# A fused decoder layer on eight cores: first chunks loaded whole, constants with x, a smaller scale table, shuffles moved, and a second V in high and low parts

### Which function is being tuned?

```python
# x, ctx: [8, 128, 256]; 16 heads of 128; codes w [256, 2048] (wo [2048, 256]); one scale for 32 rows and a column
def mxfp4_matmul(x, codes, scales):
    return x @ (codes * repeat(scales, 32, axis=0))

# 1. attention
n = layernorm(x)
q, k, v = (mxfp4_matmul(n, w[c], s[c]) + b[c] for c in "qkv")          # 16 heads
attn = softmax(q @ k.T / sqrt(128)) @ v
x = x + mxfp4_matmul(attn, wo, so) + bo
# 2. a recurrence over the 128 positions (WKV), k = layernorm(x), v = ctx
x = x + wkv(time_decay, time_first, layernorm(x), ctx)
# 3. a shared expert and 7 routed experts, the top 3 by gate, H = 256
n = layernorm(x)
x = x + ffn_shared(n) + sum(w_e * ffn_e(n) for e in range(7))          # ffn: silu(n@w1) * (n@wg) @ w2
```

### What was edited?

- x and the constants come in one load (`first`, 128 x (256 + constants)); the constants' own load and semaphore are gone, and with them the waits on it.
- The scale table comes in 64 rows instead of 128 (both halves held the same); its rounded copy is written to the lower 64 partitions, the remainder to the upper 64.
- The first two chunks are loaded whole, as all others.
- On the vector engine the maximum of group 0 and the scaling of K of group 1 come ahead of the two shuffles for V of group 1.
- SPLIT is 2: V of group 3 is, like V of group 2, in high and low parts; its high part is on ScalarE at the head of group 3, its low part on GpSimd between the multiplies of O of group 2 and O of group 3. Ahead of the second layer norm GpSimd makes one and a half low parts of experts instead of two, and between the recurrence's products and the third rstd two and a half instead of two.
- TensorE starts V of group 0 (first half of the contraction) ahead of the scores of group 0 and ends it behind them.
- 7 instead of 9 products keep TensorE warm at the start.

```diff
@@ -40,8 +40,6 @@
 
 ACT_QUERIES = 3
 
-HALVED = 2
-
 HS = 3
 STAGE = 18
 RING = 8
@@ -51,13 +49,12 @@
 
-SPLIT = 1
-SPLIT_GROUP = 2
+SPLIT = 2
 DOWNS = 2
 FIRST_SPLIT = EXP - 2 * DOWNS
 UP_AT, DOWN_AT = (0, 1, 2, 3, 5, 6, 8, 9), (4, 7, 10, 11)
 HIGH_G3, HIGH_KEYS, HIGH_X3 = 1, 4, 7
-LOW_X2, LOW_Y = 2, 4
+LOW_X2, LOW_Y = 1, 4
 
@@ -66,7 +63,7 @@
 
 EXPERTS_VECTOR = "h1 h2 h3 h4 h5 L4 h6 h7 L5 L6 L7".split()
 
-WARM_START, WARM_X2, WARM_OWN, WARM_REC = 9, 8, 1, 2
+WARM_START, WARM_X2, WARM_OWN, WARM_REC = 7, 8, 1, 2
 EPS = 1e-5
 SPREAD_0, SPREAD_1 = 3 * SCALE_ROWS, len(SPREADS) * SCALE_ROWS
 SCALE = float(DH) ** -0.5
@@ -98,7 +95,7 @@
     return DOWN_AT[e // 2]
 
-def decoder_layer(nc, x_in, scales_in, consts, rows, shuf_in, ctx_in, weights, out):
+def decoder_layer(nc, x_in, scales_in, rows, shuf_in, ctx_in, weights, out):
     with ExitStack() as stack:
         def sb(name, shape, dt=F32):
             return stack.enter_context(nc.sbuf_tensor(name, shape, dt))
@@ -113,12 +110,13 @@
         def tiles(t):
             return t.rearrange("p (k c) -> p k c", k=KT)
 
-        x, sc_raw = sb("x", [P, D]), sb("sc_raw", [P, HALF])
+        first = sb("first", [P, D + C_ALL])
+        x, cst = first[:, 0:D], first[:, D:]
+        sc_raw = sb("sc_raw", [P // 2, HALF])
         row = sb("row", [P, R_ALL])
 
         shuf_rows = sb("shuf_rows", [P, HALF])
         shuf = [sb(f"shuf{i}", [P, CHUNK]) for i in range(SHUFS)]
-        cst = sb("cst", [P, C_ALL])
         ctxT = sb("ctxT", [P, KT, S])
         ident = sb("ident", [P, P])
         spread = sb("spread", [P, P // 2, BLK], F32R)
@@ -186,9 +184,8 @@
         up_ps, hT_ps, lg_ps = [q_ps, k_ps, *bc_ps], [t_ps, s_ps, v_ps], t_ps
 
-        x_ld, scales_ld, cst_ld, row_ld, shuf_ld, ctx_ld, rows_clear = (sem(n) for n in (
-            "x_ld", "scales_ld", "cst_ld", "row_ld", "shuf_ld", "ctx_ld", "rows_clear"))
-        half_ld = [[sem(f"half_ld{i}{k}") for k in range(2)] for i in range(HALVED)]
+        x_ld, scales_ld, row_ld, shuf_ld, ctx_ld, rows_clear = (sem(n) for n in (
+            "x_ld", "scales_ld", "row_ld", "shuf_ld", "ctx_ld", "rows_clear"))
         w_ld = [sem(f"w_ld{i}") for i in range(STAGE)]
         stored = sem("stored")
 
@@ -232,7 +229,7 @@
             return w_st[i % STAGE]
 
         def loaded(eng, i):
-            eng.wait_ge(w_ld[i % STAGE], 16 * (i // STAGE + (i % STAGE >= HALVED)))
+            eng.wait_ge(w_ld[i % STAGE], 16 * (i // STAGE + 1))
 
         def parts_of(i):
 
@@ -252,7 +249,7 @@
         def whole(i):
 
             if i < SPLIT:
-                return stage(load_of(SPLIT_GROUP, V))
+                return stage(load_of(NG - SPLIT + i, V))
             return stage(FFN + expert_load(i - SPLIT))
 
         def scores_at(g, i):
@@ -276,14 +273,9 @@
 
         @block.sync
         def _(sp):
-            sp.dma_start(x[:], x_in).then_inc(x_ld, 16)
+            sp.dma_start(first[:], x_in).then_inc(x_ld, 16)
             sp.dma_start(sc_raw[:], scales_in).then_inc(scales_ld, 16)
-            for i in range(HALVED):
-                for k in range(2):
-                    at = slice(k * HALF, (k + 1) * HALF)
-                    sp.dma_start(stage(i)[:, at], weights[i][:, at]).then_inc(half_ld[i][k], 16)
-            sp.dma_start(cst[:], consts).then_inc(cst_ld, 16)
-            for i in range(HALVED, FFN + NFFN):
+            for i in range(FFN + NFFN):
 
                 last = i - STAGE
                 if last >= 0:
@@ -293,10 +285,10 @@
                     elif m == K:
                         sp.wait_ge(k_psum, g + 1)
                     elif m == V:
-                        if g != SPLIT_GROUP:
+                        if g < NG - SPLIT:
                             sp.wait_ge(v_psum, g + 1)
                         else:
-                            sp.wait_ge(w_lo, 1)
+                            sp.wait_ge(w_lo, g - (NG - SPLIT) + 1)
                     elif m == O:
                         sp.wait_ge(wo_psum, g + 1)
                     else:
@@ -372,7 +364,6 @@
             pool.tensor_scalar(centre[:, 0], ident[:], -1.0 / D, None, ALU.add).then_inc(centre_s, 1)
             for t in (past_e, past_ev, decay):
                 pool.memset(t[:, :, 0], 0.0)
-            pool.wait_ge(cst_ld, 16)
             pool.tensor_scalar(bq[:], cst[:, C_BQ:C_BQ + NH], SCALE, None, ALU.mult).then_inc(bq_s, 1)
             first = cst[:, C_FIRST:C_FIRST + KT]
             pool.tensor_scalar(u_own[:], first, 0.0, None, ALU.min)
@@ -389,8 +380,10 @@
             multiply_shuffled(3, K)
             multiply_shuffled(1, O)
             multiply_shuffled(2, O)
+            low_part(1)
             multiply(3, O)
             low_parts(0, LOW_X2)
+            low_part(SPLIT + LOW_X2, (0,))
             rstd_of(1)
 
             pool.wait_ge(ctx_ld, 16)
@@ -400,7 +393,8 @@
             for ct in range(KT):
                 pool.wait_ge(own_s, ct + 1)
                 pool.tensor_tensor(own_ev[:, ct], own_e[:, ct], ctxT[:, ct], ALU.mult).then_inc(own_v, 1)
-            low_parts(LOW_X2, LOW_Y)
+            low_part(SPLIT + LOW_X2, (1,))
+            low_parts(LOW_X2 + 1, LOW_Y)
             rstd_of(2)
             low_parts(LOW_Y, EXP + DOWNS)
 
@@ -409,13 +403,13 @@
         def _(act):
             def high_part(i):
                 if i < SPLIT:
-                    scaled(act, SPLIT_GROUP, V)
+                    scaled(act, NG - SPLIT + i, V)
                 else:
                     loaded(act, FFN + expert_load(i - SPLIT))
                 if i >= SPLIT + RING:
                     act.wait_ge(up_psum, i - RING - SPLIT + 1)
                 elif i >= RING:
-                    act.wait_ge(v_psum, SPLIT_GROUP + 1)
+                    act.wait_ge(v_psum, NG - SPLIT + i - RING + 1)
                 act.copy(parts_of(i)[0][:], whole(i)[:]).then_inc(w_hi, 1)
 
             def high_parts(a, b):
@@ -454,12 +448,11 @@
             act.wait_ge(pool_cst, 2)
             act.activation(warm[:], mhalf[:], ACT.Exp)
             act.wait_ge(scales_ld, 16)
-            act.copy(sc[:], sc_raw[:]).then_inc(sc_hi, 1)
+            act.copy(sc[0:P // 2], sc_raw[:]).then_inc(sc_hi, 1)
 
             act.wait_ge(xnT_psum, 1)
             act.copy(xnf[:], tiles(k_ps[:, 0:D])).then_inc(xn_cp, 1)
             act.copy(xnT[0][:], tiles(k_ps[:, 0:D])).then_inc(xn_hi, 1)
-            act.wait_ge(cst_ld, 16)
             act.activation(wexp[:], cst[:, C_DECAY:C_DECAY + KT], ACT.Exp).then_inc(wexp_s, 1)
             act.wait_ge(wexp_s, 1)
             act.activation(dec[:], wexp[:], ACT.Exp, scale=-1.0).then_inc(dec_s, 1)
@@ -467,8 +460,8 @@
             for g in range(NG):
                 if g < ACT_QUERIES:
                     queries(g)
-                if g == SPLIT_GROUP:
-                    high_part(0)
+                if g >= NG - SPLIT:
+                    high_part(g - (NG - SPLIT))
                 if g:
                     copy_pT(g - 1)
                 softmax_exp(g)
@@ -545,18 +538,14 @@
                 dve.wait_ge(x_kept, n)
 
             def low_scales():
-                u = slice(P // 2, P)
                 dve.wait_ge(sc_hi, 1)
-                dve.tensor_tensor(sc[u], sc_raw[u], sc[u].bitcast(F32), sub).then_inc(sc_lo, 1)
+                dve.tensor_tensor(sc[P // 2:P], sc_raw[:], sc[0:P // 2].bitcast(F32), sub).then_inc(sc_lo, 1)
 
             def scale(g, m):
 
                 c, n = load_of(g, m), SPREADS.index((g, m))
-                if c >= HALVED:
-                    loaded(dve, c)
+                loaded(dve, c)
                 for k in range(2):
-                    if c < HALVED:
-                        dve.wait_ge(half_ld[c][k], 16)
                     dve.wait_ge(bc_psum, 2 * n + k + 1)
                     half = stage(c)[:, k * HALF:(k + 1) * HALF]
                     dve.tensor_tensor(half, half, spread_banks(n)[k][:], mult).then_inc(row_mul, 1)
@@ -637,16 +626,15 @@
             dve.tensor_tensor(xnT[1][:], tiles(k_ps[:, 0:D]), xnT[0][:].bitcast(F32), sub).then_inc(xn_lo, 1)
             scale(0, K)
             scale(0, V)
-            dve.wait_ge(cst_ld, 16)
             dve.wait_ge(bq_s, 1)
 
             keys(0)
             scale(1, Q)
+            softmax_max(0)
+            scale(1, K)
             shuffle(1, V, 0)
-            softmax_max(0)
             shuffle(1, V, 1)
-            scale(1, K)
             softmax_norm(0)
             shuffle(2, Q, 0)
             shuffle(2, Q, 1)
@@ -831,21 +819,24 @@
                                        start=kt == 0, stop=kt == KT - 1)
                 mm.then_inc(ready, 1)
 
-            def project_v(g):
+            def project_v(g, between=lambda: None):
                 need(pe, v_done, g)
-                if g != SPLIT_GROUP:
+                if g < NG - SPLIT:
                     scaled(pe, g, V)
                     w = stage(load_of(g, V))
                     for kt in range(KT):
```

(19 more changed lines are left out.)

### What did one profiled run look like?

How to read it: one execution, slowest core, us unless ns; L and a number is a source line. 1 busy time by engine, 2 the same in 40 slices (tenths; PEclk the granted TensorE clock), 3 DMA queues, 4 the chain that set the end, 5 groups by cost and what they waited for, 6 DMA issues and landing times.

```text
span 80.8 us, 1379 instructions; the slowest of 8 cores (80.3 to 81.3 us)
## 1 busy us (share of the span) xinstructions
PE 72.7 (90%) x449; PEld 62.2 (77%) x449; DVE 52.0 (64%) x130; ACT 36.1 (45%) x97; POOL 55.9 (69%) x53
## 2 busy tenths in 40 slices
PE   0984997996999999999999999999799999999970
PEld 0974695765985998999995898689588888888960
DVE  0807928779938979799947342669378895066730
ACT  6120361009427293180209894099229963143500
POOL 6022850029399899999996696269999999997000
PEclk9999999999999999999999999999999999999998
DMA  0997999999999999999999999998100000000001
GB/s 18 250 153 152 350 349 317 327 357 308 318 343 349 351 321 289 361 313 340 353 314 300 316 284 314 318 332 306 71 8 0 0 0 0 0 0 0 0 0 65
DMA packets 5734, 17.27 MB, mean 214 GB/s; under 512 B 808, under 2 KB 1320, under 8 KB 5728
## 3 DMA queue, kind: packets, MB, share of 16 engines
q1 hardware_dynamic: 5728, 17.20, 67.4%
HBM read 17.06 MB, written 0.13 MB: 213 GB/s over the span
## 4 chain that ended last, share of the span: by engine, by line
PE 64%; DMA 10%; DVE 10%; SPq 9%; issue 2%; POOL 1%; ACT 0%; DVEq 0%
DMA shuf_rows<-shuf_in 10%; PE w_ps L882 9%; PE k_ps L830 7%; PE bc_ps L797 7%; PE q_ps L830 4%; PE w_ps L1021 4%; PE v_ps L840 4%; PE t_ps L872 4%; PE q_ps L797 4%; PE k_ps L797 4%; PE w_ps L797 4%; SPq L304 3%; PE s_ps L855 3%; SPq L308 2%; DVE dinv L708 2%
## 5 line engine op out<-in xcount | busy, mean ns | idle before, releaser
L344 POOL TENSOR_TENSOR w_st<-w_st,shuf 128x512 f32<-128x512 f32 x12 | 15.1, 1282 | 7.9 <-DMA w_st<-weights 6.0
L438 ACT ACTIVATE s_ps<-s_ps,nmx 128x128 f32<-128x128 f32 x14 | 4.7, 339 | 12.7 <-DVE nmx L602 10.2
L830 PEld LDWEIGHTS q_ps<-xnf,w_st 128*128 128x128 f32 x64 | 7.7, 192 | 1.6 <-issue 1.5
L570 DVE STREAM_SHUFFLE shuf<-shuf_rows 128x512 f32<-128x512 f32 x12 | 8.6, 739 | 0.0
L830 PE MATMUL k_ps<-xnf,w_st 128*128 128x128 f32 x64 | 7.9, 277 | 0.7 <-DVE w_st L562 0.7
L830 PEld LDWEIGHTS k_ps<-xnf,w_st 128*128 128x128 f32 x64 | 7.5, 192 | 0.9 <-DVE w_st L562 0.9
L830 PE MATMUL q_ps<-xnf,w_st 128*128 128x128 f32 x64 | 7.9, 276 | 0.2 <-DVE w_st L562 0.2
L882 PE MATMUL w_ps<-w_st,oT 128*128 128x256 f32 x32 | 7.9, 379 | 0.0
L351 POOL TENSOR_TENSOR w_st<-w_st 128x1024 f32<-128x1024 f32 x3 | 7.1, 2360 | 0.0
L882 PEld LDWEIGHTS w_ps<-w_st,oT 128*128 128x128 f32 x32 | 5.7, 190 | 1.0 <-issue 0.5
L329 POOL TENSOR_TENSOR w_s1l<-w_st,w_s1h 128x1024 fp32r<-128x1024 f32 x2 | 4.8, 2382 | 1.3 <-ACT w_s1h L419 1.3
(11 more groups left out here) (254 smaller groups left out, 183.3 us busy)
## 6 DMA issues: line engine op xcount, KB each, us to landing
w_st<-weights SPq DMA_DIRECT2D x29, 512.0 KB, 16.6
w_st<-weights SPq DMA_DIRECT2D x4, 256.0 KB, 5.9
sc_raw<-scales_in SPq DMA_DIRECT2D x1, 256.0 KB, 4.4
row<-rows SPq DMA_DIRECT2D x1, 135.0 KB, 17.2
x<-x_in SPq DMA_DIRECT2D x1, 128.0 KB, 2.3
ctxT<-ctx_in SPq DMA_DIRECT2D x1, 128.0 KB, 17.4
out<-x SPq DMA_DIRECT2D x1, 128.0 KB, 1.7
shuf_rows<-shuf_in SPq DMA_DIRECT2D x4, 28.0 KB
```

The source lines that it names most:

```text
L344: p = pool.tensor_tensor(half, half, by, ALU.mult)
L438: a = act.activation(at, at, ACT.Exp, bias=nmx[:, i:i + 1], accum_out=rsum[:, i:i + 1])
L570: dve.stream_shuffle(shuf[n % SHUFS][:, k * HALF:(k + 1) * HALF], shuf_rows[:], [2 * n + k] * BLK).then_inc(shuffled, 1)
L830: mm = pe.matmul(ps[:, i * S:(i + 1) * S], w[:, at:at + DH], xnf[:, kt], start=kt == 0, stop=kt == KT - 1)
```

### How long did it take before?

| | before |
|---|---|
| device time, median of 3 runs | 83.59 us (83.36 to 83.66) |
| device time of the profiled execution | 83.13 us |
| span of the page's core (of the 8 cores) | 80.8 us (80.3 to 81.3) |
| busy share: PE, PEld, DVE, ACT, POOL | 90%, 77%, 64%, 45%, 69% |
| DMA moved | 17.27 MB, mean 214 GB/s |
| granted TensorE clock of the cores | 0.996 to 1.000 |

### What was predicted before the run?

Around the change TensorE was taken as the bound, working without pause from 20.32 us if the vector engine and GpSimd hand it scaled weights in time. -1.4 + 1.0 = -0.4 us gave 83.2 us, between 82.3 and 84.0.

### Faster or slower?

Change in run time: +1.4%.

| | before | after |
|---|---|---|
| device time, median | 83.56 us (83.36 to 83.66) | 85.12 us (84.44 to 85.79) |
| ratio to before | | 1.0144 (95% interval 1.0101 to 1.0187) |
| spans of the 8 cores, profiled execution | 80.3 to 81.3 us, mean 80.7 | 80.1 to 83.9 us, mean 81.6 |
| PE, DVE, ACT, POOL busy | 72.7, 52.0, 36.1, 55.9 us | 74.0, 53.2, 36.9, 58.4 us |

The change made the kernel 1.4% slower; 83.2 us was predicted. The device time is set by the slowest core, so both the mean over the cores and their spread count. The profiled execution after is the longest of the four (85.79 us).

What follows compares the result with a forecast made beforehand.

Steps and rivals of the forecast that it cites:

- a step of the prediction that held: Behind attention, half a low part (1.2 us) on GpSimd ahead of the third rstd gives back about 1.0 us.
- the start of K of group 1 1.7 us earlier: At the start, fewer and longer loads and shuffles behind the scalings bring K of group 1 1.7 us earlier.
- 1.7 down to 1.4: From K of group 1 to the end of attention: 1.7 us earlier start, 1.4 us earlier end, as GpSimd follows in part.
- -1.4 + 1.0: Whole kernel: attention ends 1.4 us earlier, about 1.0 us is given back behind it, in sum -0.4 us.
- The rival that it named: Loads no earlier, GpSimd late, attention gains 0.5 us or less, tail loses 1.1: 84.2 us; slower by over 0.5% had 0.18.
- V of the last group to wait for its low part: End of attention: V of the last group waits on GpSimd's one more low part, 2.37 us, between two O multiplies.

Runs made afterwards that it cites:

- the kernel with the three causes taken away: Changed kernel with 9 warming products, V of group 3 in f32 with old low-part places, keys of group 1 ahead of a shuffle: ratio 0.9888 to before.

### Why was the prediction wrong?

**The main cause of the outcome, a step of the prediction that held.** The kernel became 1.4% slower because the change puts half a low part (1.29 us) ahead of the third rstd (that of the last layer norm) on GpSimd, where GpSimd had no idle time. The prediction said that this gives back about 1.0 us; it was 1.05 us (22.42 to 23.47 us from the first expert product to the end, on every core alike). Two runs show it: with one whole low part moved behind that rstd, and all other work as changed, the part took 22.48 us and the kernel 0.999 of the time before instead of 1.0144; with V of the last group in f32 again it took 22.47 us and the ratio was 0.9994.

**The step that failed: "the start of K of group 1 1.7 us earlier".** This start, of the projection of K for the second group of heads, was 0.75 us earlier in the mean of the cores (19.77 to 19.02 us) and 1.0 us later on the latest core (20.32 to 21.31), which set the time of that execution; in the traces of two kernels with the same start code the latest core was at 19.6 us. The prediction gave no rows for its 1.7 us: it argued from the load waits of one core and treated the start of the first product as given. From the first product of Q of group 0 to K of group 1 the cores did save 1.6 us (10.86 to 9.24 us), but that first product came 0.87 us later (8.91 to 9.77 us). Two things stood against it. First, it left out of the sum that 7 instead of 9 products warm TensorE. With 7 the warming ended at 5.3 us, and in the six traces of kernels with 7 the first pair of products that spread scales took 1.0 us or more instead of 0.70 on 24 of 48 cores; with 9 it did so on 3 of 24, in the kernel before on none. With 9 put back alone the start came at 18.66 us in the mean and the ratio fell from 1.0144 (1.0101 to 1.0187) to 1.0076 (1.0033 to 1.0119); the intervals overlap. Second, the first loads did not land as much earlier as taken. In the changed kernel the conversion of the scale table started between 3.9 and 7.3 us, before between 3.9 and 5.6, though it has half the bytes; and Q waited for the whole first chunk, 1.31 us on a core of the run with 9 warming products. How much of the late start is luck of the one traced execution is open.

**A wait that the prediction did not see.** On the vector engine the two shuffles for V of group 1 now stand behind the scaling of K of group 1; so four shuffles stood between that scaling and kT, the keys of group 1, and TensorE waited 0.67 us ahead of the scores. The part from K of group 1 to the first expert product took 39.15 instead of 38.51 us. The prediction took 0.3 us of loss there (1.7 down to 1.4), and put it down to GpSimd, which gets its first shuffled rows no earlier. Both limits were there, close to each other. With the keys moved ahead of one shuffle, 9 warming products and the split undone, the wait ahead of the scores was gone, yet the part still took 38.96 us: TensorE now stood ahead of O of group 1 until GpSimd had multiplied its chunk, and the part ended 0.45 us later than in the kernel before. So attention and recurrence together ended 0.13 us earlier in the mean (58.31 to 58.17 us at the first expert product) and not 1.4.

**The sum.** Of the two terms of -1.4 + 1.0, the second was right and the first was 0.13. The mean core then lost 0.9 us. The spread between the cores, which the prediction did not price, added about 0.2 us in the mean of the executions. The rival that it named, loads that come no earlier, attention that gains 0.5 us or less and a tail that loses 1.1 us, came nearest; its 84.2 us was still short of 85.12, because attention gained only 0.13 us, with the later first product and the wait ahead of the scores against it.

**What was right besides.** The prediction expected V of the last group to wait for its low part, and it did: TensorE's weight load waited 0.35 to 0.39 us for it on every core. So the split of this V brought nothing by itself: the part from K of group 1 to the first expert product was 39.15 us in the median with it and without it.

**What stays open.** Which form of the first loads is at fault. With the table in 128 rows the ratio was 1.0027 (0.9971 to 1.0083), with only the halves back 1.0197 (two executions), and with all loads back 84.7 us; these do not make one picture. In one trace each the conversion of the table started at 3.9 to 7.3 us in the changed kernel, at 4.2 to 4.9 with 128 rows alone, at 3.9 to 5.6 with the halves alone, and at 4.0 to 6.6 with both; a start that differs from execution to execution needs more traces than there are. That the changed loads with the new order are worth having shows in the kernel with the three causes taken away: 0.9888 (0.9826 to 0.9950, two executions) of the time before.

### What carries over to other kernels?

Before work is added ahead of a tiny instruction that others wait for (here an rstd of 0.55 us on GpSimd), look whether that engine has idle time between the last input and it; if there is none, put the new work behind it: the same low parts in the other order were worth 1.5%. Read the start of a kernel on all cores and in more than one execution, since the slowest core sets the time: here the mean start came 0.75 us earlier and that of one core 1 us later. Count products that only keep TensorE warm as a change of their own: with two of them left out, the first real products were slow on half of the cores. When a wait is taken away, look which engine is next in line: here 0.67 us ahead of the scores gave 0.19 us, as GpSimd stood close behind.

### What did the runs show of the hardware?

- TensorE ran at half rate at the start although the profile's granted clock read 1.00. In the changed kernel on core 2 the products of 128x512 from 8.88 us on started 0.43 us apart, with a granted clock of 1.00 in every stretch from 4 to 12 us; in the kernel before they started 0.23 us apart. The Trainium skill, "TensorE: Matmul & The Clock Gate", section "Wait — 56ns, not 53.3ns?", has 426.7 ns from start to start for 512 columns while the array is cold and 215.7 ns once warm; the trace agrees with both to 0.02 us. The granted clock alone therefore does not tell a slow start; the spacing of like products does.
- Like starts had three outcomes. Behind the warming of 7 products TensorE ran the first pair at full rate (0.70 us, behind 1.74 us of idle time on core 6 of the changed kernel), or at half rate (1.19 us, behind 1.73 us on core 2), or at full rate and then for about 3 us at a granted clock of 0.5, the 1.2 GHz level (16 products of Q in 2.9 to 3.4 us instead of 2.02). The last was seen on 6 of 48 cores with 7 warming products and on 1 of 24 with 9. The idle time alone does not decide: with all loads put back, core 7 was slow behind 0.15 us of it. Why one core took one course and another the next is not told by these traces.
- Half the bytes did not land sooner. The scale table of 64 rows (128 KB) landed 2.7 to 6.0 us after its issue over the cores of the changed kernel and 2.6 to 4.4 us with the first chunks in halves behind it; that of 128 rows (256 KB) landed after 2.7 to 4.4 us in the kernel before and 2.7 to 5.3 us with all loads put back.
- A low part of 128x512 took 1.29 us on GpSimd, one of 128x1024 2.36 us. The vector engine's product of the same 128x512 shape took 0.68 us, half of GpSimd's 1.28.
